# Symmetric attention scores dealt round the row tiles, and two groups of elementwise work moved from VectorE to GpSimd

## The chip, the cores and the metric

One Trainium2 chip; the kernel runs on one core. The metric is the device time of one launch in microseconds (us). The kernel before takes 2606.62 us, the median of three runs (2606.28 to 2608.12).

## The reference

Sixteen graphs of 512 nodes with 384 features each go through a residual network of two blocks. Each block normalises `x`, applies a ReLU, runs two attention layers over the graph's adjacency matrix and adds the result to `x`. Layers 0 and 1 of the kernel are the first block's, layers 2 and 3 the second's.

```python
def layer01(h, wl, b_l, ws, b_s, wr, b_r, g, beta):        # block 1: scores are symmetric
    u = einsum('bid,bjd->bij', h, h) / sqrt(384)
    delta = softmax(u) * adjacency
    attn = delta / (sum(delta, -1) + 1e-10)
    ctx = (attn * upper) @ (h @ wl.T + b_l) + diag(attn) * (h @ ws.T + b_s) \
        + (attn * lower) @ (h @ wr.T + b_r)
    return relu(layernorm(ctx) * g + beta)

def layer23(h, W_left, W_right, W_lin, b_lin, a, b):        # block 2: explicit scores
    u = (h @ (h @ W_left.T).T) on and above the diagonal, (h @ (h @ W_right.T).T) below it, / sqrt(384)
    d = exp(u) * adjacency
    ctx = (d / (sum(d, 2) + 1e-10)) @ (h @ W_lin.T + b_lin)
    return relu(layernorm(ctx) * a + b)
```

## The kernel before

The sixteen graphs are worked in eight pairs; `b` is the graph of the pair (0 or 1) and `l` the layer (0 to 3). A graph's 512 rows are four row tiles of 128 (`NT` = 4), its 384 features three chunks (`NC` = 3). The first pair is written out, pairs two to seven are turns of a hardware loop, the eighth is written out again. An engine runs its own instructions in the order in which `sections` (the list of sections) names them, and semaphores join the engines.

Each product is made of three matmuls on rounded parts: high times high, high times low, low times high (`split_product`, L516). So one job of TensorE on three chunks is nine matmuls. A high part is a rounded copy (ScalarE), a low part is the value less its high part (VectorE, or GpSimd for `hTlo`).

The sections of one graph and layer, with the names of the jobs that TensorE runs in them:

- `T`: `h` is transposed (L560); ScalarE makes `hThi` and `hTf`, GpSimd `hTlo` (L1116).
- `E`, layers 0 and 1: the scores, `U0` to `U3`, one for each row tile, of nine matmuls. The matrix is symmetric, so tile `i` only has the columns from `min(128 i, 256)` on: 512, 384, 256 and 256 columns. ScalarE copies the blocks right of the diagonal out of tile 0 (L744) and two blocks out of tile 1 (L747), and in section `F`, behind job `V0`, `complete_scores` (L545) puts them, transposed, into tiles 1 to 3: five transposes. `E`, layers 2 and 3: `M0` to `M5`, the weights of the scores times `h`.
- `F`, layers 0 and 1: the values `V0` to `V7` on TensorE, while VectorE takes the row maxima (layer 1 only, L828; tile 0's already in `E`), ScalarE the exponentials and VectorE the masks (L915), the low parts of the values (L796) and the parts on the diagonal (`diagonal_parts`, L838 and L841).
- `F` and `H`, layers 2 and 3: jobs `V0`, then `UA` and `UB` for each row tile, then `V1` to `V3`. VectorE picks the scores by the adjacency matrix (L946 to L962), GpSimd adds the diagonal block (L1158), ScalarE takes the exponential (L766), VectorE weighs it (`weigh`, L804), ScalarE makes the high part (`att_hi`, L713) and VectorE the low part (`att_lo`, L800).
- `H`, layers 0 and 1: `HS0` to `HS3`, to which VectorE adds a bias (L981). `D`, layer 1 only: 20 transposes of the attention in five banks (L617).
- `K`: the attention times the values, jobs `C0` to `C3`, and the layer's statistics on VectorE. In layers 2 and 3, `C0` waits before each of its four groups of three matmuls for that tile's high and low parts of attention and values (`rows_ready`).
- `L`: ScalarE normalises (L688). `R`: gain times `n` on VectorE (`gain`, L859), plus the offset on GpSimd (`affine`, L1099), then ReLU and residual on VectorE (L865).

A graph's `R` is not run at once: it is a guest in a later section of the other graph (table `GUEST`). Layer 1's of graph 0 is the guest of section `F` of graph 1 in layer 1, written F(1,1) from here on. Likewise the statistics and the normalisation of the next block's input run beside another section (table `BESIDE`): in F(1,1), F(0,2) and F(1,3). ScalarE's four normalisations of such an input (L682) fill `n`, from which the next `T` transposes.

Eight PSUM banks are handed round the jobs in turn; a job waits until the engine that last read its bank is done.

```python
        to = slice(min(i * P, S - MIN_COLS), S)
        ...
        pe.wait_ge(above_done.sem, above_done.at(e_turn(it, b, l), (b, l, 1)))
        for t in range(1, NT):
            dst = bank[bank_of[("U", b, l, t)]]
            for j in range(min(t, NT - 2)):
                ins = pe.transpose(dst[:, j * P:(j + 1) * P], (upper, lower)[j][:, t - 1 - j, :], ident[:, :])
```

## Time and profile before

| what | value |
|---|---|
| median of three runs | 2606.62 us |
| the profiled execution's own time | 2605.56 us |
| its span in the trace | 2603.8 us |
| TensorE matmuls busy | 2514.2 us, 97% |
| VectorE busy | 1843.9 us, 71% |
| ScalarE busy | 1098.4 us, 42% |
| GpSimd busy | 846.8 us, 33% |
| mean granted TensorE clock | 0.991 |

The time is that of a whole launch; the span runs from the first to the last instruction that the profiler recorded. Busy shares count the time in which at least one instruction of that engine was in progress. Matmuls overlap each other, so a matmul's own duration is longer than its distance to the next one, and a job's cost is read from the starts of its first matmul and of the next job's.

### The profile page before, as it was taken

To read this page: it belongs to the slowest core of one execution; us is meant where nothing else is said; L and a number is where in the kernel's file an instruction comes from. 1 tells how busy PE (TensorE), PEld (TensorE's weight loads), DVE (VectorE), ACT (ScalarE), POOL (GpSimd) and SP (SyncE) were. 2 spreads that over 40 slices of the span, in tenths; PEclk is the share of its full clock that TensorE was granted. 3 is DMA by queue.
4 is the path that set the end of the run, shared out by engine and by line. 5 is a ranking of instruction groups with operands and counts; after the bars stand their busy time and mean duration, and the time that the engine had idled before them with its cause. 6 is when DMAs were issued, how large, how long until landed. Compare 5 with 4: busy or idle time off the path is not lost.

```text
span 2603.8 us, 43142 instructions
## 1 busy us (share of the span) xinstructions
PE 2514.2 (97%) x14496; PEld 2387.0 (92%) x14496; DVE 1843.9 (71%) x4780; ACT 1098.4 (42%) x2093; POOL 846.8 (33%) x1014
## 2 busy tenths in 40 slices
PE   7999999999999999999999999999999999999997
PEld 7998999999999999998999989999899989999897
DVE  4686686866768666786677856778577785777756
ACT  4444444443443444434443444434444443443343
POOL 3234431343313332243321433214332233322333
PEclk9999999999999999999999999999999999999999
DMA  6202141122212222121221212212122021331110
GB/s 213 92 16 100 77 141 64 71 73 66 98 64 78 66 85 80 64 89 58 83 82 61 89 58 100 79 47 89 58 100 98 28 89 58 107 108 35 39 58 25
DMA packets 80952, 200.91 MB, mean 77 GB/s; under 512 B 6480, under 2 KB 39760, under 8 KB 80720
## 3 DMA queue, kind: packets, MB, share of 16 engines
q1 hardware_dynamic: 80720, 197.95, 22.1%
q8 instruction: 129, 2.11, 0.3%
q14 instruction: 103, 0.84, 0.1%
HBM read 171.19 MB, written 26.74 MB: 76 GB/s over the span
## 4 chain that ended last, share of the span: by engine, by line
PE 67%; DVE 15%; issue 8%; ACT 6%; POOL 4%; DVEq 0%; ACTq 0%; POOLq 0%
PE bank L516 64%; PE bank L560 2%; ACT n L682 2%; DVE n L1023 2%; DVE xstats L814 1%; DVE n L1020 1%; DVE hs L859 1%; DVE stats L1034 1%; DVE vlo L796 1%; DVE n L1016 1%; ACT n L688 1%; DVE e L804 1%; POOL hTlo L1116 1%; DVE e L915 1%; POOL hs L1099 1%
## 5 line engine op out<-in xcount | busy, mean ns | idle before, releaser
L516 PE MATMUL bank<-whi,hThi 128*128 128x384 f32 x1536 | 524.6, 342 | 20.3 <-issue 14.2
L516 PE MATMUL bank<-wlo,hThi 128*128 128x384 f32 x1536 | 520.5, 339 | 0.0
L516 PE MATMUL bank<-whi,hTlo 128*128 128x384 f32 x1536 | 520.1, 339 | 0.0
L1116 POOL TENSOR_TENSOR hTlo<-hTf,hThi 128x512 fp32r<-128x512 f32 x192 | 252.8, 1324 | 490.5 <-ACT hTf L731 486.8
L516 PEld LDWEIGHTS bank<-whi,hThi 128*128 128x128 f32 x1536 | 291.5, 190 | 23.9 <-issue 20.1
L516 PEld LDWEIGHTS bank<-wlo,hThi 128*128 128x128 f32 x1536 | 292.0, 190 | 1.4
L516 PEld LDWEIGHTS bank<-whi,hTlo 128*128 128x128 f32 x1536 | 291.8, 190 | 0.0
L735 ACT ACTIVATE vhi<-bank 128x512 fp32r<-128x512 f32 x192 | 113.1, 595 | 377.2 <-PE bank L516 377.2
L516 PE MATMUL bank<-vhi,hThi 128*128 128x256 f32 (+1 forms) x768 | 241.2, 314 | 6.6 <-issue 5.7
L516 PE MATMUL bank<-vhi,hTlo 128*128 128x256 f32 (+1 forms) x768 | 237.3, 309 | 0.0
L516 PE MATMUL bank<-vlo,hThi 128*128 128x256 f32 (+1 forms) x768 | 237.2, 309 | 0.0
L516 PE MATMUL bank<-hThi,wlo 128*128 128x512 f32 x576 | 227.5, 395 | 0.0
L516 PE MATMUL bank<-hTlo,whi 128*128 128x512 f32 x576 | 227.4, 395 | 0.0
L516 PE MATMUL bank<-hThi,whi 128*128 128x512 f32 x576 | 227.4, 395 | 0.0
L516 PE MATMUL bank<-vhi,attThi 128*128 128x386 f32 x640 | 221.6, 346 | 0.0
L516 PE MATMUL bank<-vhi,attTlo 128*128 128x386 f32 x640 | 216.4, 338 | 0.0
L516 PE MATMUL bank<-vlo,attThi 128*128 128x386 f32 x640 | 216.3, 338 | 0.0
L796 DVE TENSOR_TENSOR vlo<-bank,vhi 128x384 fp32r<-128x384 f32 x256 | 140.6, 549 | 102.7 <-ACT vhi L669 102.5
L884 DVE TENSOR_TENSOR vlo<-bank,vhi 128x512 fp32r<-128x512 f32 x192 | 130.6, 687 | 103.5 <-ACT vhi L735 103.2
L766 ACT ACTIVATE e<-e 128x512 f32<-128x512 f32 x128 | 80.8, 631 | 285.5 <-POOL e L1158 285.5
L1158 POOL TENSOR_TENSOR e<-e,lower 128x128 f32<-128x128 f32 x128 | 93.4, 730 | 330.4 <-DVE e L949 184.4
L688 ACT ACTIVATE n<-n,off,rs 128x384 f32<-128x384 f32 x256 | 160.3, 698 | 87.0 <-DVE off L1061 87.0
(132 smaller groups left out, 5981.6 us busy)
## 6 DMA issues: line engine op xcount, KB each, us to landing
whi<-w_kept SPq DMA_DIRECT2D x84, 576.0 KB, 3.9
wlo<-w_kept SPq DMA_DIRECT2D x84, 576.0 KB, 4.9
adjT<-in_adj_t_dram SPq DMA_DIRECT2D x16, 1024.0 KB, 7.6
adj<-in_adj_dram SPq DMA_DIRECT2D x16, 1024.0 KB, 9.6
xin<-in_x_dram SPq DMA_DIRECT2D x32, 384.0 KB, 3.3
out_dram<-x SPq DMA_DIRECT2D x32, 384.0 KB, 3.0
w_kept<-whi SPq DMA_DIRECT2D x12, 576.0 KB, 5.8
w_kept<-wlo SPq DMA_DIRECT2D x12, 576.0 KB, 6.5
```

What stands on the lines that cost most here:

```text
L516: ins = pe.matmul(dst, a, c, start=(k == 0), stop=(k == total - 1))
L560: ins = pe.transpose(dst[:, t * P:(t + 1) * P], n[:, t, i * P:(i + 1) * P], ident[:, :])
L682: act.activation(n[:, t, :], src[:, t, :], ACT.Identity, bias=xvec["off"][:, b, ph, t:t + 1], scale=xvec["root"][:, b, ph, t:t + 1]).then_ ...
L688: act.activation(n[:, t, :], n[:, t, :], ACT.Identity, bias=vecs["off"][:, b, l, t:t + 1], scale=vecs["rs"][:, b, l, t:t + 1]).then_inc(no ...
L735: act.activation(mhi[:, i, :], source_of("M", b, l, i)[:, :], ACT.Copy).then_inc(mhi_done.sem, 1)
L766: act.activation(e[:, t, :], e[:, t, :], ACT.Exp, scale=SCALE).then_inc(exp_done.sem, 1)
L796: dve.tensor_tensor(dst, source_of("V", b, l, i)[:, 0:D], hi.bitcast(F32), ALU.subtract).then_inc(vlo_done.sem, 1)
L804: dve.tensor_tensor(e[:, t, :], e[:, t, :], adjt[b][:, t, :], ALU.mult).then_inc(weighted_done.sem, 1)
L884: dve.tensor_tensor(mlo[:, i, :], source_of("M", b, l, i)[:, :], mhi[:, i, :].bitcast(F32), ALU.subtract).then_inc(mlo_done.sem, 1)
L1023: dve.scalar_tensor_tensor(out=n[:, t, :], in0=bias[:, 1, :], scalar=sums[:, t, 1:2], in1=n[:, t, :], op0=ALU.mult, op1=ALU.add).then_inc( ...
L1116: pool.tensor_tensor(htlo[b][:, c, :], htf[:, relu_done.index[(b, l, c)] % HRING, :], hthi[b][:, c, :].bitcast(F32), ALU.subtract).then_in ...
L1158: pool.tensor_tensor(blk, blk, lower[:, t, :], ALU.add).then_inc(scores_done.sem, 1)
```

## The change

- **Scores.** Table `OWN` deals the ten different blocks of the symmetric matrix round the tiles: tile 0 computes column blocks 0, 1 and 2, tile 1 blocks 1, 2 and 3, tile 2 blocks 2 and 3, tile 3 blocks 0 and 3 (one moving operand of two separate stretches). That is 384, 384, 256 and 256 columns. Table `MIRRORED` lists the six blocks that are transposed into place; tile 0 now needs one too, from tile 3.
- **Copies and waits.** ScalarE makes four copies, one for each tile, and `complete_scores` waits for all four. A new semaphore `own_done` counts the computed tiles; `full["U"]` counts completed ones. Tile 0's maximum and exponential move behind the transposes.
- **Low parts of explicit attention.** `att_lo` goes from VectorE to GpSimd, with the same tensors (four for each graph in layers 2 and 3).
- **Guest's gain.** The four gains of graph 0, layer 1 in F(1,1) go from VectorE to GpSimd, ahead of each offset.
- **Order on VectorE in F of layers 0 and 1.** `diagonal_parts` of layer 1 stand behind all eight low parts; the aggregate of the input that runs beside stands one step earlier, its root on GpSimd too, its offset ahead of the diagonal parts. In H of layers 2 and 3 the last `weigh` stands first.

```diff
+    OWN = [(0, 1, 2), (1, 2, 3), (2, 3), (0, 3)]
+    MIRRORED = [(0, 1), (0, 2), (1, 2), (1, 3), (2, 3), (3, 0)]
...
-                pe.wait_ge(above_done.sem, above_done.at(e_turn(it, b, l), (b, l, 1)))
-                for t in range(1, NT):
+                pe.wait_ge(above_done.sem, above_done.at(e_turn(it, b, l), (b, l, NT - 1)))
+                for t in range(NT):
                     dst = bank[bank_of[("U", b, l, t)]]
-                    for j in range(min(t, NT - 2)):
-                        ins = pe.transpose(dst[:, j * P:(j + 1) * P], (upper, lower)[j][:, t - 1 - j, :], ident[:, :])
+                    for k, (i, j) in enumerate(MIRRORED):
+                        if j == t:
+                            ins = pe.transpose(dst[:, i * P:(i + 1) * P], (upper, lower)[k // NT][:, k % NT, :], ident[:, :])
                     ins.then_inc(full["U"].sem, 1)
...
-                        to = slice(min(i * P, S - MIN_COLS), S)
+                        step = OWN[i][1] - OWN[i][0]
+                        def own(a):
+                            return a.rearrange("p (t q) -> p t q", q=P)[:, OWN[i][0]:OWN[i][-1] + 1:step, :]
                         dst = open_bank(job, it, last)
-                        ins = split_product(dst[:, to], [(hthi[b][:, c, cols], htlo[b][:, c, cols], hthi[b][:, c, to], htlo[b][:, c, to])
-                                                         for c in range(NC)])
+                        split_product(own(dst[:, :]), [(hthi[b][:, c, cols], htlo[b][:, c, cols], own(hthi[b][:, c, :]), own(htlo[b][:, c, :]))
+                                                       for c in range(NC)]).then_inc(own_done.sem, 1)
...
+                    for t in range(NT):
+                        held = [k for k, (i, j) in enumerate(MIRRORED) if i == t]
...
+                        place = (upper, lower)[held[0] // NT][:, held[0] % NT:held[-1] % NT + 1, :]
+                        act.wait_ge(own_done.sem, own_done.at(it, (b, l, t)))
+                        act.activation(place, source_of("U", b, l, t)[:, first * P:(first + len(held)) * P].rearrange("p (j q) -> p j q", q=P),
+                                       ACT.Copy).then_inc(above_done.sem, 1)
...
-                if s == "E" and l in MAXED:
-                    dve.wait_ge(above_done.sem, above_done.at(it, (b, l, 0)))
-                    row_max(b, l, 0, it)
...
                     for t in range(NT):
-                        if guest:
+                        if guest and guest[:2] != (0, 1):
                             gain(guest[0], guest[1], t, guest[2])
...
-                    for t in range(1, NT if l in MAXED else 1):
+                    for t in range(NT if l in MAXED else 0):
                         row_max(b, l, t, it)
...
-                            if i == NT + 2:
+                            if i == NT + 1:
                                 aggregate_x(*beside, x_turn(it, *beside))
...
-                        if l in MAXED and i >= NT:
-                            diagonal_parts(b, l, i - NT, it)
-                    if beside:
-                        offset_x(*beside, x_turn(it, *beside))
+                        if beside and i == 2 * NT - 1:
+                            offset_x(*beside, x_turn(it, *beside))
+                    if l in MAXED:
+                        for t in range(NT):
+                            diagonal_parts(b, l, t, it)
...
-                        if t >= 2:
-                            att_lo(b, l, t - 2, it)
...
                 if s == "H" and not soft:
-                    value_lo(b, l, 1, it)
                     weigh(b, l, NT - 1, it)
-                    att_lo(b, l, NT - 2, it)
-                    value_lo(b, l, 2, it)
-                    att_lo(b, l, NT - 1, it)
-                    value_lo(b, l, 3, it)
+                    for t in range(1, NT):
+                        value_lo(b, l, t, it)
...
+            def att_lo(b, l, t, it):
+                pool.wait_ge(ahi_done.sem, ahi_done.at(it, (b, l, t)))
+                pool.tensor_tensor(atlo[:, t, :], e[:, t, :], athi[:, t, :].bitcast(F32), ALU.subtract).then_inc(alo_done.sem, 1)
...
+                    if (b, l) == (0, 1):
+                        pool.wait_ge(norm_done.sem, norm_done.at(it, (b, l, t)))
+                        pool.tensor_tensor(hs[:, t, :], n[:, t, :], gb[:, 0, :], ALU.mult).then_inc(gain01_done.sem, 1)
+                        pool.wait_ge(gain01_done.sem, gain01_done.at(it, (b, l, t)))
+                    else:
+                        pool.wait_ge(gain_done.sem, gain_done.at(it, (b, l, t)))
                     pool.tensor_tensor(hs[:, t, :], hs[:, t, :], gb[:, 1, :], ALU.add).then_inc(affine_done.sem, 1)
...
-                        if i == 2 * NT - 1 and beside:
+                        if i == 2 * NT - 2 and beside:
                             root_x(*beside, x_turn(it, *beside))
...
+                        if t >= 2:
+                            att_lo(b, l, t - 2, it)
+                if s == "H" and not soft:
+                    for t in range(NT - 2, NT):
+                        att_lo(b, l, t, it)
```

What moves on the engines, at three places. First TensorE, in section `E` of layers 0 and 1, the matmuls of the last chunk of `U3`, `V0` and the transposes behind it, after the change (a shape of 128x2x128 is two separate blocks):

```order
L522 MATMUL bank<-hThi 128x2x128
L522 MATMUL bank<-hTlo,hThi 128x2x128
L522 MATMUL bank<-hThi,hTlo 128x2x128
L522 MATMUL bank<-whi,hThi 128x384
...
L551 MATMUL bank<-ident,lower 128x128
L551 MATMUL bank<-ident,upper 128x128 x4
L551 MATMUL bank<-ident,lower 128x128
```

Before, the first three had the shape 128x256, and the transposes were two from `upper` and then `lower`, `upper`, `lower`.

Second VectorE in F(1,1), before: the gains (`hs<-n,gb`) stand between the first row maximum and the other three, and the diagonal parts between the low parts of the values.

```order
L828 TENSOR_REDUCE rmax<-bank 128x1 [waits full_U,above_done]
L830 TENSOR_SCALAR nmax<-rmax 128x1 [waits max_done]
L859 TENSOR_TENSOR hs<-n,gb 128x384 [waits norm_done,gb_in,adj_in1]
L859 TENSOR_TENSOR hs<-n,gb 128x384 [waits norm_done] x3
L828 TENSOR_REDUCE rmax<-bank 128x1 [waits full_U]
...
L796 TENSOR_TENSOR vlo<-bank,vhi 128x384 [waits vhi_done]
L838 ISA diag_scratch,diag<-e,ident 128x128 [waits diag_done,masked_done]
L838 ISA diag 128x1
L841 TENSOR_TENSOR lower<-e,m_lo 128x128
L851 SCALAR_TENSOR_TENSOR xoff<-xmv,xroot 128x4 [waits xroot_done]
L981 TENSOR_TENSOR hs<-bank,bias 128x384 [waits full_HS,bias_in2]
```

The same place after the change: no gains, four row maxima in a row, and `xoff` ahead of all four diagonal parts.

```order
L831 TENSOR_REDUCE rmax<-bank 128x1 [waits full_U,adj_in1]
L833 TENSOR_SCALAR nmax<-rmax 128x1 [waits max_done]
...
L803 TENSOR_TENSOR vlo<-bank,vhi 128x384 [waits vhi_done] x2
L854 SCALAR_TENSOR_TENSOR xoff<-xmv,xroot 128x4 [waits xroot_done]
L841 ISA diag_scratch,diag<-e,ident 128x128 [waits diag_done,masked_done]
L841 ISA diag 128x1
L844 TENSOR_TENSOR lower<-e,m_lo 128x128
...
L979 TENSOR_TENSOR hs<-bank,bias 128x384 [waits full_HS,bias_in2]
```

Third GpSimd in F(0,2) and H(0,2), after the change; before, the four `e<-e,lower` and the root were all it had there.

```order
L1162 TENSOR_TENSOR e<-e,lower 128x128 [waits right_done] x2
L1091 TENSOR_TENSOR xroot<-xva,half 128x4 [waits xva_done]
L1162 TENSOR_TENSOR e<-e,lower 128x128 [waits right_done]
L1087 TENSOR_TENSOR attTlo<-e,attThi 128x512 [waits ahi_done]
L1162 TENSOR_TENSOR e<-e,lower 128x128 [waits right_done]
L1087 TENSOR_TENSOR attTlo<-e,attThi 128x512 [waits ahi_done] x3
L1120 TENSOR_TENSOR hTlo<-hTf,hThi 128x512 [waits relu_done,hThi_done] x3
```

The low parts now stand in GpSimd's queue between the scores and the `hTlo` of the next `T`.

## Rows read from the trace of the kernel before

**Rows 1.** Page, parts 1 and 4: busy time; the chain by engine.
```profile
PE 2514.2 (97%) x14496; PEld 2387.0 (92%) x14496; DVE 1843.9 (71%) x4780; ACT 1098.4 (42%) x2093; POOL 846.8 (33%) x1014
...
PE 67%; DVE 15%; issue 8%; ACT 6%; POOL 4%; DVEq 0%; ACTq 0%; POOLq 0%
```
**Rows 2.** Waits of PE: waiter and releaser, total us, times, longest us.
```profile
PE bank L560 <- ACT n L682: 25.1, 16, 12.0
PE bank L516 <- issue: 19.9, 6, 5.7
PE bank L516 <- DVE linlo L796: 17.0, 32, 1.5
```
**Rows 3.** Windows, PE alone: U0, U1, transposes of E(1,1). Length, busy (count), clock, DMA.
```profile
1107.36:1109.41 2.05, 2.05 (x10) 1.00 0.03 8
1109.41:1111.00 1.59, 1.59 (x10) 1.00 0.01 5
1114.73:1115.19 0.46, 0.46 (x6) 1.00 0.00 0
```
**Rows 4.** Windows, PE alone: jobs UB2 (one stretch) and UB3 (two), 256 columns each.
```profile
1170.19:1171.25 1.06, 1.06 (x10) 1.00 0.01 1
1172.80:1173.88 1.08, 1.08 (x10) 1.00 0.00 0
```
**Rows 5.** Timeline of H(0,2): ACT, a copy of a value tile out of PSUM.
```profile
1179.87 0.47 ACT L669 ACTIVATE linhi<-bank 128x384 fp32r<-128x384 f32 x1
```
**Rows 6.** Windows, PE alone: D and T of (0,1), then of (1,1); timeline: T(0,2).
```profile
1093.27:1096.68 3.41, 3.41 (x34) 1.00 0.02 5
1132.45:1137.98 5.53, 3.85 (x34) 1.00 0.99 391
...
1136.71 1.53 PE L560 MATMUL bank<-ident,n 128*128 128x128 f32 x12 [1.49 <-ACT n L682]
```
**Rows 7.** Timeline of F(1,1) and H(1,1): DVE, last row ACT. Start, us.
```profile
1114.47 3.63 DVE L859 TENSOR_TENSOR hs<-n,gb 128x384 f32<-128x384 f32 x4
...
1120.38 0.15 DVE L830 TENSOR_SCALAR nmax<-rmax 128x1 f32<-128x1 f32 x1
...
1121.76 0.56 DVE L796 TENSOR_TENSOR vlo<-bank,vhi 128x384 fp32r<-128x384 f32 x1 [1.23 <-ACT vhi L669]
...
1133.96 1.95 DVE L981 TENSOR_TENSOR hs<-bank,bias 128x384 f32<-128x384 f32 x4
...
1134.08 2.50 ACT L682 ACTIVATE n<-x,xoff,xroot 128x384 f32<-128x384 f32 x4 [7.16 <-DVE xoff L851]
```
**Rows 8.** Timeline of F(1,1): POOL, DVE. Then groups by form over the span.
```profile
1115.17 1.22 POOL L1099 TENSOR_TENSOR hs<-hs,gb 128x384 f32<-128x384 f32 x1 [1.80 <-DVE hs L859]
...
1115.55 2.55 DVE L859 TENSOR_TENSOR hs<-n,gb 128x384 f32<-128x384 f32 x2
...
L1116 POOL TENSOR_TENSOR hTlo<-hTf,hThi 128x512 fp32r<-128x512 f32 x192 | 252.8, 1324 | 490.5 <-ACT hTf L731 486.8
...
L800 DVE TENSOR_TENSOR attTlo<-e,attThi 128x512 fp32r<-128x512 f32 x128 | 104.6, 818 | 0.0
...
L804 DVE TENSOR_TENSOR e<-e,adjT 128x512 f32<-128x512 f32 x128 | 87.2, 681 | 0.0
```
**Rows 9.** Windows, PE alone: job C0 of K(0,2), K(1,2) and K(1,3).
```profile
1180.25:1184.96 4.71, 2.91 (x15) 1.00 0.00 0
1222.26:1224.47 2.21, 2.21 (x15) 1.00 0.80 279
1301.13:1304.31 3.18, 2.66 (x15) 1.00 0.93 322
```
**Rows 10.** Timeline of H(0,2): ACT; PE's fourth group of C0.
```profile
1178.83 0.61 ACT L766 ACTIVATE e<-e 128x512 f32<-128x512 f32 x1
1179.35 0.61 ACT L713 ACTIVATE attThi<-e 128x512 fp32r<-128x512 f32 x1
...
1181.56 0.63 ACT L713 ACTIVATE attThi<-e 128x512 fp32r<-128x512 f32 x1 [1.22 <-DVE e L804]
...
1184.38 0.41 PE L516 MATMUL bank<-linhi,attThi 128*128 128x386 f32 x1 [0.30 <-DVE linlo L796]
```

More of the change, by code:

```diff
@@ L175, in occupants @@
         return {j: (k[0], 1 - k[1]) for j, k in before.items() if k}
-    ROW_KEYS = [(b, l, t) for s, b, l in LOOP if l in SOFT and s in "EF" for t in ([0] if s == "E" else range(1, NT))]
+    ROW_KEYS = keys("F", SOFT, NT)
+    OWN = [(0, 1, 2), (1, 2, 3), (2, 3), (0, 3)]
+    MIRRORED = [(0, 1), (0, 2), (1, 2), (1, 3), (2, 3), (3, 0)]
     MAX_KEYS = [(b, l, t) for b, l, t in ROW_KEYS if l in MAXED]
@@ L304, in program @@
         norm_done = signal("norm_done", keys("K", BOTH, NT))
-        gain_done = signal("gain_done", keys("R", BOTH, NT))
+        gain_done = signal("gain_done", [k for k in keys("R", BOTH, NT) if k[:2] != (0, 1)])
+        gain01_done = signal("gain01_done", [k for k in keys("R", BOTH, NT) if k[:2] == (0, 1)])
         affine_done = signal("affine_done", keys("R", BOTH, NT), lead=3)
@@ L653, in _ @@
             pe.wait_ge(const_done, 3)
-            turns(pe, run, [*full.values(), row1_done])
+            turns(pe, run, [*full.values(), own_done])
         def source_of(kind, b, l, i):
```

29 lines of the change are left out of this document (8 added, 21 removed).

## The prediction

> **What bounds the kernel now.** I read the page first. TensorE is busy 97% of the span and makes up 67% of the chain that ended last, VectorE 15% of it [rows 1]. So there are two ways to save time: less TensorE work, at its full price, and shorter stalls of TensorE, up to what they last. The reader is to see in the view of waits that the stalls are small and few in kind [rows 2]: TensorE waits 25.1 us in 16 times for ScalarE's normalised input (12.0 of it once, at the very start), 17.0 us in 32 times for the low parts of the values (`linlo`), and 19.9 us in 6 times for nothing that is shown, which is the jump of the hardware loop and weights of the first pair. The change touches the first two kinds. All other work of VectorE, ScalarE and GpSimd is hidden, so taking it off an engine is worth nothing except just ahead of these two waits. Then I read TensorE job by job, and at each stall the other engines' order of time.
>
> **Part A, the scores.** They are made 32 times (16 graphs, layers 0 and 1). The nine matmuls of 512 columns take 2.05 us, nine of 384 take 1.59 [rows 3]. Tile 0 goes from the one to the other, tiles 1 to 3 keep their widths: 0.46 us less. A sixth transpose is added; five take 0.46 us [rows 3], and the first matmul behind them starts late, so I take 0.11 for one. Net 0.35 us, times 32: **11.2 us less**. Tile 3's operand is now two separate blocks, and so is its place in the bank. A moving operand in two stretches costs nothing here: UB3, of two, takes 1.08 us and UB2, of one, 1.06 [rows 4]. For the destination no row exists; the nearest, UB3, says nothing lost, the far bound is that it costs like 384 columns, 1.59 for 1.08, which would turn A into 5 us more.
>
> Where the cover is: TensorE now waits for ScalarE's fourth copy, of tile 3. Behind U3 comes V0, nine matmuls of 384, 1.59 us [rows 3]; the copy has 128 columns and takes less than a copy of 384, 0.47 us [rows 5]. That leaves about 0.8 us, and I cost the wait at nothing. On ScalarE the other graph's normalisation is queued behind that fourth copy. In F(1,1) and its like the normalisation waits for the statistics of `K`, which come later than U3 anyway; at the loop's jump, where they come earlier, it is delayed by a bit over 1 us, and the jump (about 3 us of idle TensorE, rows 2's "issue") hides it. The exponential of tile 0 moves behind the transposes; V4 is the first that waits for its bank, three jobs or 4.7 us later, so that is hidden too.
>
> **Part B, F(1,1) to K(1,1), once a pair.** From the start of `D` to the end of `T` the graph 0 takes 3.41 us, graph 1 5.53: 2.12 us of stall, 1.49 of it for `n` [rows 6]. Its cause is VectorE, which works from the gains to the last bias at 1135.91 with one pause of 1.23 us [rows 7]. The four gains take 3.63 us and the three maxima behind them 2.43 (1118.10 to 1120.53), 0.81 each. After the change four maxima start when the transposes are through (1115.19 now [rows 3], less 0.35, and 0.2 until the result is seen: about 1115.1) and end at 1118.35, 2.2 us sooner; ScalarE's exponentials follow one behind another, so I let the first low part start 1.9 us sooner than 1121.76. Against that stands GpSimd. It now works from 1114.5, when VectorE's gains begin today, on eight operations of 1.22 us [rows 8], to about 1124.3. While it ran one, VectorE's gains took 1.28 us each (2.55 for two) where the two ahead of them took 1.08 together [rows 7, 8]: an operation with two inputs in SBUF stands still until GpSimd's ends. Two masks and a residual or two are caught like that, up to 0.7 each; I take 1.5 us. So the last bias ends at 1135.91 - 1.9 + 1.5 = 1135.5 instead of 1135.91. `n` is no longer last: its offset is now ahead of the diagonal parts, and ScalarE's four (2.50 us [rows 7]) end before 1135. What is late next is that bias, whose bank `T`'s last four transposes need, and then VectorE's five low parts of `D` at 0.6 each. C0's fifth group then comes about 1.4 us sooner than now, 0.35 of it already counted in A. I take 1.0 us a pair, **8 us**. Bounds: nothing (the lock takes all that the gains gave) and 2.3 us a pair, 18 us (the whole stall and the late C0).
>
> **Part C, C0 of K(0,2).** It takes 4.71 us against 2.21 in K(1,2), which has no stall [rows 9]: 2.50 lost. The last group starts at 1184.38, released by `linlo` [rows 10], so without a stall it would be 1181.9. After the change: the exponential of tile 3 ends at 1179.44 as before, `weigh` (0.68 [rows 8]) is now VectorE's next and ends at 1180.2, and ScalarE's last high part can start right behind the value copy that ends at 1180.34 instead of at 1181.56 [rows 5, 10]; it ends at 1180.97. GpSimd's low parts: `attTlo<-e,attThi` has the shape and types of `hTlo`, which takes it 1.32 us, against 0.82 on VectorE [rows 8]. Tile 2's high part is there at 1179.96, so tile 2's low part ends at 1181.4, tile 3's at 1182.7, and the group starts at 1182.9: 1.5 us saved, 1.0 left, now for GpSimd. Here a rule speaks against the change. The Trainium skill (GPSIMD Engine Reference, When to use GPSIMD) leaves elementwise work to VectorE, since GpSimd is about twice as slow on two inputs. The trace agrees: 1.32 against the 0.68 of `weigh`, of the same size. By the rule's factor two, as an estimate, tile 3's low part would come 0.1 us later and C be 10 us. In the first pair the stall is smaller; in all **11 us**. Bounds: 0 and 18.5 us.
>
> **Part D, C0 of K(1,3).** 3.18 us against 2.21 [rows 9]: 0.97 lost, by the same chain. The same 1.5 us covers all of it: **8 us** over eight pairs, 0 at worst. In K(1,2) and K(0,3) no normalisation of 2.50 us stands ahead of the last exponential, so the chain is early, and GpSimd's 1.3 us in place of 0.7 is hidden.
>
> What goes off VectorE elsewhere (the other low parts), the moved maxima and diagonal parts of graph 0 in layer 1, and `hTlo` behind the low parts on GpSimd I cost at nothing: TensorE has no stall there, and ScalarE needs over 2 us for the copies and the first `hThi` before GpSimd is wanted. No DMA and no wait of SP changes.
>
> **Sum.** 11.2 + 8 + 11 + 8 = 38 us. The profiled execution took 2605.56 us (its span 2603.8 and 1.8 around it), 1.1 under the median. 2605.6 - 38 = 2567.6, by the median 2568.6. I say **2569**.
>
> **Rivals.**
>
> *1. Only A is real (2594).* GpSimd's slower work and the lock give back what B, C and D save, because the same chain only changes hands. For it: VectorE's low parts cost 0.82 there, GpSimd's 1.32. Against: the chain of C0 also loses two positions in VectorE's queue. Time: 2605.6 - 11.2. Chance 0.14.
>
> *2. Slower by the lock (2612 to 2628).* Place: H of layers 2 and 3, four times a pair. If GpSimd starts tile 2's low part just before the last `weigh`, this one stands still for up to 1.3 us, the high part behind it too, and the last low part is queued behind: 1.3 + 0.5 (one more exchange) + 0.6 (1.32 for 0.68) = 2.4 us later than in my working. K(0,2) and K(1,3) would then be 0.9 us worse than now. K(1,2) and K(0,3) have at most 2.50 less 1.0 in hand; I take 1.2, so they lose 1.2 each. That is 4.2 us a pair, 34 in all; less A's 11, with B at nothing, 2628, and with half of it caught 2612. It decides from 1.4 us a pair on. Against: `weigh` can start at 1179.5 and tile 2's high part is only there at 1179.96, so `weigh` is first. Chance 0.07. The Trainium skill has the mechanism as a rule (SBUF — State Buffer, Who interferes with whom): a VectorE instruction with two SBUF inputs and a GpSimd instruction that reads SBUF exclude each other, and the second fully blocks until the first is done. By that rule, the trace's gains of 1.28 us agree.
>
> *3. Tile 3's split destination costs (2585).* A becomes -5 instead of 11. Chance 0.05.
>
> *4. Every stall goes (2551).* B at 18, C at 18.5, D at 8, A at 11: 55 us. It needs the lock to cost little and GpSimd's low parts to overlap. Chance 0.10.
>
> **How the numbers follow.** My forecast (2556 to 2584) has 0.60, the rivals 0.14, 0.07, 0.05 and 0.10, and 0.04 is left for about no change. A measurement of this kernel tells 0.2%, 5 us, from nothing. Faster by more: 0.60 + 0.14 + 0.05 + 0.10 = 0.89; within: 0.04; slower: 0.07. The range 2551 to 2596 takes in the forecast, rivals 1 and 3 and the near half of 4, and leaves out some 0.16.
>
> **What would show it.** A: tile 0's nine matmuls at 1.6 us, U3 at 1.1, six transposes at 0.55, no wait of TensorE for ScalarE's copies. B: no gains in VectorE's row of F(1,1), masks there longer than 0.7 us while GpSimd works, the wait of `T` for `n` gone from the view of waits and some 1 us of waiting for VectorE's bias left. C: C0 of K(0,2) at about 3.2 us, released by GpSimd's `attTlo`; D: C0 of K(1,3) at 2.2. I am wrong if a wait of TensorE for ScalarE appears behind V0, if U3 takes 1.6, or if C0 of K(1,2) and K(0,3) grows beyond 2.3 us.

## The result, and the profile after

The changed kernel takes 2571.96 us, the median of four runs (2568.04 to 2573.57), against 2606.45 for the kernel before beside it: ratio 0.9866, 95% interval 0.9849 to 0.9883. The profiled execution took 2572.92 us, its span is 2571.2. Forecast were 2569 and faster. The number is near; of its four terms, that of the scores came out at about half of what was forecast.

The page of the changed kernel, parts 1 and 4:

```profile
PE 2502.4 (97%) x14528; PEld 2392.6 (93%) x14528; DVE 1753.9 (68%) x4620; ACT 1109.3 (43%) x2157; POOL 1053.0 (41%) x1174
...
PE 81%; issue 7%; DVE 6%; ACT 4%; POOL 2%; DVEq 0%; ACTq 0%; POOLq 0%
```

Against [rows 1], 206 us of work moved to GpSimd, VectorE lost 90, and its share of the chain fell from 15% to 6%. The waits of TensorE (waiter and releaser, total us, times, longest):

```profile
PE bank L522 <- issue: 22.9, 12, 5.5
PE bank L566 <- ACT n L688: 12.2, 2, 11.9
PE bank L623 <- DVE hs L979: 5.3, 8, 1.0
PE bank L522 <- POOL wlo L1083: 4.1, 1, 4.1
```

Of the wait for `n` (25.1 us in 16 waits, [rows 2]) only two at the start are left, the 17.0 us behind `linlo` are gone (what C0 of K(0,2) still waits is put down to issue, hence twelve waits of that kind for six), and the bias of `HS` now holds `D4` eight times, 0.7 us each. A wait that I didn't expect is the last: for the low part of the first weights, 4.1 us where the kernel before has 2.1.

Windows of the changed kernel, TensorE alone (length, busy and count, clock, DMA): U0, U3 and the transposes of E(1,1); then `D` with `T` of (1,1); then all from U0 of E(1,1) to `T`(0,2); then C0 of K(0,2) and of K(1,3).

```profile
1094.73:1096.32 1.59, 1.59 (x11) 1.00 0.04 10
1098.94:1100.02 1.08, 1.08 (x11) 1.00 0.00 0
1101.60:1102.18 0.58, 0.58 (x8) 1.00 0.00 0
1119.43:1124.14 4.71, 4.02 (x33) 1.00 1.01 381
1094.73:1122.42 27.69, 27.10 (x171) 1.00 0.26 91
1166.00:1169.26 3.26, 2.92 (x16) 1.00 0.00 0
1285.34:1287.56 2.22, 2.22 (x16) 1.00 0.88 282
```

The first three are as forecast [rows 3, 4]: 0.46 off, nothing for the split destination, 0.11 for the sixth transpose. `D` and `T` fell from 5.53 to 4.71 [rows 6], C0 from 4.71 to 3.26 and from 3.18 to 2.22 [rows 9]. The fifth is the one to keep in mind. In the kernel before it runs from 1107.36 [rows 3] to 1136.71 [rows 6], 29.35 us.

VectorE in F(1,1) of the changed kernel, start and length:

```profile
1107.03 0.68 DVE L914 TENSOR_TENSOR e<-e,adj 128x512 f32<-128x512 f32 x1
1107.63 0.55 DVE L803 TENSOR_TENSOR vlo<-bank,vhi 128x384 fp32r<-128x384 f32 x1
1108.10 1.04 DVE L914 TENSOR_TENSOR e<-e,adj 128x512 f32<-128x512 f32 x1
1109.06 1.39 DVE L868 SCALAR_TENSOR_TENSOR x<-hs,xin 128x384 f32<-128x384 f32 x1
...
1114.78 0.54 DVE L868 SCALAR_TENSOR_TENSOR x<-hs,xin 128x384 f32<-128x384 f32 x1
```

And GpSimd in the same stretch:

```profile
1105.92 1.04 POOL L1099 TENSOR_TENSOR hs<-n,gb 128x384 f32<-128x384 f32 x1
1107.03 1.55 POOL L1103 TENSOR_TENSOR hs<-hs,gb 128x384 f32<-128x384 f32 x1
1108.55 1.49 POOL L1099 TENSOR_TENSOR hs<-n,gb 128x384 f32<-128x384 f32 x1
```

The mutual lock is there. The mask that starts together with GpSimd's operation at 1107.03 takes 0.68, and GpSimd's is drawn out to 1.55 from 1.04; the mask that starts in the middle of it takes 1.04; and the residual behind that one, in the middle of GpSimd's next, takes 1.39, where it takes 0.54 once GpSimd is done with the gains. `vlo`, which has one operand in PSUM, stays at 0.55. The rule that the prediction took from the Trainium skill (SBUF — State Buffer, Who interferes with whom) describes this, and these rows agree with it.

### The profile page after: what moved, and what is told of

It reads as the page before. It is cut to its first block, busy times and chain, and to the rows that moved or that the text cites. A ratio compares the mean times of both kernels' runs of the same rounds, so it can differ in the third digit from the quotient of the medians.

```text
span 2571.2 us, 43303 instructions
## 1 busy us (share of the span) xinstructions
PE 2502.4 (97%) x14528; PEld 2392.6 (93%) x14528; DVE 1753.9 (68%) x4620; ACT 1109.3 (43%) x2157; POOL 1053.0 (41%) x1174
## 4 chain that ended last, share of the span: by engine, by line
PE 81%; issue 7%; DVE 6%; ACT 4%; POOL 2%; DVEq 0%; ACTq 0%; POOLq 0%
PE bank L522 78%; PE bank L566 3%; DVE e L914 1%; POOL hTlo L1120 1%; ACT n L694 1%; ACT e L699 1%; DVE n L1018 1%; ACT attThi L784 1%; PE bank L551 1%; DVE n L1015 1%; ACT n L688 1%; DVE x L868 1%; DVE vlo L803 1%; DVE stats L1029 0%; POOL rs L1174 0%
## 5 line engine op out<-in xcount | busy, mean ns | idle before, releaser
L522 PE MATMUL bank<-whi,hThi 128*128 128x384 f32 x1536 | 525.6, 342 | 23.8 <-issue 16.2
```

The lines of the kernel that those rows point to most:

```text
L522: ins = pe.matmul(dst, a, c, start=(k == 0), stop=(k == total - 1))
```

## The experiments

Twelve kernels ran, in three groups of four, each group on one chip beside the kernel before, five rounds each; the changed kernel's first measurement is a group of its own. The columns behind the ratio are worked out from the starts of TensorE's jobs in each trace, as means over the eight pairs: from U0 of E(1,1) to `T`(0,2), from there to C1 of K(1,1), and C0 of K(0,2) and of K(1,3). The last column is the mean, over the five places where the hardware loop jumps back, of the stretch from U0 of E(0,0) to V4 of F(0,0). All in us.

| kernel | median | ratio to before, 95% | U0 to T(0,2) | T(0,2) to C1 | C0 K(0,2) | C0 K(1,3) | at the jumps |
|---|---|---|---|---|---|---|---|
| before | | 1 | 29.37 | 4.24 | 4.53 | 3.18 | 17.1 |
| changed | 2571.96 | 0.9866 (0.9849 to 0.9883) | 27.76 | 4.64 | 3.09 | 2.20 | 18.0 |
| changed, run again | 2559.37 | 0.9843 (0.9829 to 0.9856) | 27.75 | 4.64 | 3.10 | 2.20 | 15.3 |
| scores only | 2609.90 | 1.0023 (1.0013 to 1.0033) | 30.23 | 4.58 | 4.44 | 3.18 | 16.7 |
| no scores | 2565.44 | 0.9854 (0.9839 to 0.9869) | 27.78 | 4.64 | 3.10 | 2.20 | 15.8 |
| gains on VectorE | 2578.32 | 0.9908 (0.9892 to 0.9923) | 29.08 | 4.65 | 3.10 | 2.20 | 16.3 |
| old order in F | 2575.22 | 0.9897 (0.9882 to 0.9912) | 28.85 | 4.41 | 3.08 | 2.20 | 16.2 |
| low parts on VectorE | 2593.05 | 0.9964 (0.9950 to 0.9978) | 27.76 | 4.64 | 4.59 | 3.18 | 16.7 |
| the same, last weighting first | 2566.90 | 0.9864 (0.9849 to 0.9879) | 27.77 | 4.64 | 3.38 | 2.20 | 15.7 |
| scores only, (1,1) as before | 2603.46 | 1.0007 (0.9998 to 1.0016) | 29.36 | 4.40 | 4.60 | 3.17 | 16.4 |
| changed, (1,1) and (0,0) as before | 2558.38 | 0.9832 (0.9819 to 0.9846) | 27.75 | 4.64 | 3.10 | 2.20 | 16.3 |
| before, U1 of (1,1) whole | 2602.42 | 1.0000 (0.9991 to 1.0009) | 29.36 | 4.24 | 4.52 | 3.18 | 16.4 |
| last low part on VectorE | 2567.89 | 0.9867 (0.9852 to 0.9882) | 27.94 | 4.65 | 3.23 | 2.21 | 16.0 |
| blocks below on GpSimd | 2566.26 | 0.9861 (0.9846 to 0.9876) | 28.08 | 4.60 | 3.10 | 2.20 | 16.1 |

The changed kernel itself came out at 0.9866 and at 0.9843. So a difference of ratios from two groups says nothing below some 0.25%, 6 us. The job distances of these two traces agree to 0.02 us; smaller things are read from them, but each is from one execution, and a single pair in which TensorE ran at 1.2 GHz for a while moves a mean by up to 0.2 us.

**The scores alone.** The other parts of the diff are left out:

```diff
-    ROW_KEYS = [(b, l, t) for s, b, l in LOOP if l in SOFT and s in "EF" for t in ([0] if s == "E" else range(1, NT))]
+    ROW_KEYS = keys("F", SOFT, NT)
+    OWN = [(0, 1, 2), (1, 2, 3), (2, 3), (0, 3)]
+    MIRRORED = [(0, 1), (0, 2), (1, 2), (1, 3), (2, 3), (3, 0)]
...
-                if s == "E" and l in MAXED:
-                    dve.wait_ge(above_done.sem, above_done.at(it, (b, l, 0)))
-                    row_max(b, l, 0, it)
```

> The kernel before with the scores' part of the change alone: the blocks dealt round the tiles, four copies, six transposes. Theory E (the scores save 0.47 us in each of 32 jobs U0, 15 us, and cost about 9 us where the loop turns, since the transposes now come later in a stretch at half clock): the time falls by 5 to 8 us, to about 2600, and the stretch from U3 to V0 and the transposes behind it are as long at the loop's jump as in the changed kernel (12 to 13 us from U3's start to V3's, against 10.9 before). Rival (the cost at the jump comes from another part, such as GpSimd's or VectorE's new order): it falls by 13 to 15 us, to about 2592, and that stretch stays at 10.9 us. My prediction had 11.2 us for this part, 2595.

Neither: 1.0023, slower than the kernel before, the interval above 1. U0 is 0.46 shorter in every section, 15 us in all, and the time is up by 6. The jumps are no place for it: 16.7 us against 17.1. The waits of TensorE in this kernel:

```profile
PE bank L564 <- ACT n L686: 25.9, 14, 13.1
...
PE bank L621 <- DVE vlo L801: 4.4, 8, 0.6
PE bank L520 <- POOL wlo L1089: 4.1, 1, 4.1
...
PE bank L621 <- DVE hs L982: 2.5, 8, 0.4
```

and its window from U0 of E(1,1) to `T`(0,2):

```profile
1112.24:1142.41 30.17, 27.77 (x171) 1.00 0.28 101
```

TensorE has 0.35 us less to do there and needs 0.8 us more. Why, the timeline of the same stretch shows (ScalarE, GpSimd, VectorE; start, length, operation, in brackets the idle time and who ended it):

```profile
1117.24 1.01 POOL L1166 TENSOR_TENSOR rs<-vb,half 128x4 f32<-128x4 f32 x1 [9.98 <-DVE vb L1051]
...
1118.29 0.16 DVE L1062 SCALAR_TENSOR_TENSOR off<-mv,rs 128x4 f32<-128x4 f32 x1 [1.12 <-POOL rs L1166]
1118.49 2.51 ACT L692 ACTIVATE n<-n,off,rs 128x384 f32<-128x384 f32 x4 [0.47 <-DVE off L1062]
1119.30 3.67 DVE L864 TENSOR_TENSOR hs<-n,gb 128x384 f32<-128x384 f32 x4 [0.85 <-ACT n L692]
...
1122.90 0.68 DVE L833 TENSOR_REDUCE rmax<-bank 128x1 f32<-128x512 f32 x1
```

VectorE's queue to F(1,1) begins with the statistics of graph 0, that is where K(0,1) ends and U0 begins. The offset of graph 0 is there 6.05 us after U0 (1118.29 - 1112.24). Shorter scores bring nothing of this forward. The four gains follow, and only then the maxima, of which tile 0's now stands here; before, it filled a gap while `n` was being made. That is some 0.8 us more in VectorE's queue, and TensorE gets it at the end, as the waits on lines L621 and L564.

The 4.58 us from there to C1 is another matter. Six pairs have 4.2 to 4.3, as before, and two have 5.6; in those TensorE was granted the full clock for only a part. The windows from `T`(0,2) to C1 of such a pair and of one of the others:

```profile
498.61:504.23 5.62, 5.62 (x27) 0.70 0.68 272
1142.41:1146.63 4.22, 4.22 (x27) 1.00 0.77 314
```

That makes 2.8 us of the kernel's loss. In the kernel before no pair has it, though the wait for `n` ahead of it is as long (1.49 us); why it comes in two pairs of eight here I can't say.

**More work for TensorE in that section.** If this holds, TensorE's time in E(1,1) is free, in the kernel before too:

```diff
-                        to = slice(min(i * P, S - MIN_COLS), S)
+                        to = slice(0 if (b, l, i) == (1, 1, 1) else min(i * P, S - MIN_COLS), S)
```

> The kernel before with more work for TensorE: in the scores of graph 1, layer 1, tile 1 computes all 512 columns instead of 384 (the block left of the diagonal is overwritten by its transpose, as without it). Theory (TensorE's time in that section is free, since T(0,2) waits for a chain that starts when K(0,1) ends and has nothing to do with the scores' columns): U1 there takes 2.05 instead of 1.59 us, 3.7 us over eight pairs, but the distance from U0 to T(0,2) stays at 29.4 us and the time at that of the kernel before, within 1.5 us. Rival (the 0.46 us is paid): 3 to 4 us slower, the distance 29.8.

Ratio 1.0000. The windows of U1 and of the whole distance in this kernel:

```profile
1109.41:1111.46 2.05, 2.05 (x11) 1.00 0.01 4
1107.36:1136.69 29.33, 27.90 (x170) 1.00 0.29 103
```

U1 is 0.46 us longer, V0 comes later by that, `T`(0,2) doesn't. Columns of this section cost nothing, so there is nothing to save in them.

**Scores alone, without that section.** Graph 1 of layer 1 keeps the old scheme (`KEPT = {(1, 1)}`), with tile 0's maximum in section `E`:

```diff
+    KEPT = {(1, 1)}
+    ROW_KEYS = [(b, l, t) for s, b, l in LOOP if l in SOFT and s in "EF"
+                for t in (([0] if (b, l) in KEPT else []) if s == "E" else range(1 if (b, l) in KEPT else 0, NT))]
+    def own_of(b, l):
+        return [(0, 1, 2, 3), (1, 2, 3), (2, 3), (2, 3)] if (b, l) in KEPT else [(0, 1, 2), (1, 2, 3), (2, 3), (0, 3)]
```

> The kernel with the scores' part alone, but graph 1 of layer 1 keeps the old scheme (tile 0 whole in section E, its maximum taken there). Theory M (in F(1,1) VectorE is the bound up to C0, so the maximum of tile 0, now behind the transposes, delays everything: V0 to C0 grew from 24.8 to 26.5 us and C0 from 2.9 to 3.9, 2.7 us a pair, 21 in all): the time falls by 15 to 19 us against the scores-only kernel's 2609.9, to 2591 to 2595, under the kernel before by 8 to 12. Rival (the loss comes from six transposes and four copies wherever they are, or from the clock at the jump): 2 to 5 us less than the scores-only kernel, still no faster than the kernel before.

The place is right, the size was wrong. The distance is back from 30.23 to 29.36, that of the kernel before: 0.87 us a pair, 7 us. The one behind it went from 4.58 to 4.40 because one pair instead of two ran at 1.2 GHz for a part there; the others have 4.2 to 4.3 in both kernels. I had taken 2.7 from a single pair. The time fell by 0.16% and not below the kernel before, nearer to what the rival says than to the theory's 15 to 19 us. In the three sections that are still dealt, 24 jobs by 0.35 should give 8.4 us. Of these the start takes 2.0, and F(0,1), H(0,1), T(0,2) and K(0,2) give back some 4.4 between them in small waits, which I didn't follow further.

**The change without the scores.**

> The changed kernel without the scores' part: everything that went to GpSimd and the new orders stay, scores as before. Theory E: 5 to 8 us above the changed kernel, 2577 to 2580. Rival (the edge's cost comes from the other parts): 13 to 15 us above it, 2585 to 2587, with the slow stretch at the jump still there. In F(1,1) the wait of T for the bias should stand as in the changed kernel or be shorter, since tile 0's maximum is again taken in section E.

Neither: 0.9854 lies between the two values of the changed kernel. The distance U0 to `T`(0,2) is 27.78 with the old scores and 27.76 with the new, though U0 to V0 is 5.79 and 5.29: in this section the whole scores' part is worth 0.02 us. ScalarE shows why, first with the old scores (U0 at 1093.39), then in the changed kernel (U0 at 1094.73):

```profile
1099.63 2.51 ACT L690 ACTIVATE n<-n,off,rs 128x384 f32<-128x384 f32 x4 [2.01 <-DVE off L1055]
...
1104.69 1.24 ACT L671 ACTIVATE vhi<-bank 128x384 fp32r<-128x384 f32 x3
```

```profile
1100.97 2.51 ACT L694 ACTIVATE n<-n,off,rs 128x384 f32<-128x384 f32 x4 [0.47 <-DVE off L1056]
...
1106.04 1.25 ACT L675 ACTIVATE vhi<-bank 128x384 fp32r<-128x384 f32 x3
```

In both, the normalisation of graph 0 starts 6.24 us after U0, when its offset is there; the four exponentials stand behind it without a pause, and the first value is rounded 11.3 us after U0. From there VectorE's queue runs to the last bias. The chain begins where K(0,1) ends; what follows the offset is VectorE's gains in the kernel before and ScalarE's exponentials here, but in neither do the scores' columns enter.

Outside the eight stretches from U0 of E(0,0) to V4, the changed kernel is 5.8 us shorter than this one, nearly all of it in the two sections E(1,0) and E(0,1) with what follows them; of the stretches, the two without a jump or a start give another 0.8, and the start costs 1.9. So the scores' part is worth 4.7 us in the changed kernel, and what it does at the five jumps, some 2 us by its matmuls, can't be told from one execution to the next. The wait for the first weights:

```profile
PE bank L518 <- POOL wlo L1082: 2.1, 1, 2.1
```

So the 2.0 us more at the start belong to the scores. ScalarE rounds the first weights behind section `E`, hence behind its fourth copy, and GpSimd's low part of the weights waits for that.

**Dealt only where it can pay.** The changed kernel with `KEPT = {(1, 1), (0, 0)}`:

> The changed kernel, with the old scheme of scores in graph 1 of layer 1 and in graph 0 of layer 0 (the one whose transposes come right behind the loop's jump); the other two sections are dealt. Theory: each dealt section away from the jump is worth 0.35 us a pair, 5.6 us in all less 1.2 us that F(0,1) gave back: 4 to 5 us under the kernel without the scores' part (2565.4), so 2560 to 2562. Rival (dealing is worth nothing anywhere, since what follows waits for VectorE or ScalarE): 2564 to 2567.

0.9832, the fastest kernel measured here. Outside the eight stretches its jobs take 5.9 us less than without the scores' part, more than the 4 to 5 expected, so the rival falls. It is no more than the changed kernel's 5.8 either. What it has ahead of that one is the start, 17.8 us for 20.8. Against the changed kernel's better result, 0.9843, the gain is within what two groups can tell.

**What the gains are worth, and the order in F.** First the four gains go back to VectorE:

```diff
                     for t in range(NT):
-                        if guest and guest[:2] != (0, 1):
+                        if guest:
                             gain(guest[0], guest[1], t, guest[2])
```

> The changed kernel with the four gains of graph 0, layer 1 back on VectorE. Theory L (the port that VectorE and GpSimd share gives back what the four gains of 3.6 us freed, so that only the new order, which takes n out of T's waits, is worth anything): within 3 us of the changed kernel, 2569 to 2575, and VectorE's last bias of F(1,1) ends at about the same distance from V0 (23 us). Rival (the moved gains carry part B): 8 to 16 us slower than the changed kernel, 2580 to 2588, and the wait for that bias grows by 1 to 2 us a pair.

The rival. The distance grows by 1.32 us, 10.6 in all, and the ratio by 0.42% over the changed kernel's first value. The view of TensorE's waits names the place:

```profile
PE bank L621 <- DVE hs L977: 12.8, 8, 1.6
```

The bias is waited for 12.8 us where the changed kernel has 5.3. The lock doesn't give back all that the gains freed. Then the old order, with the gains on GpSimd:

```diff
-                            if i == NT + 1:
+                            if i == NT + 2:
                                 aggregate_x(*beside, x_turn(it, *beside))
...
-                        if beside and i == 2 * NT - 1:
-                            offset_x(*beside, x_turn(it, *beside))
-                    if l in MAXED:
-                        for t in range(NT):
-                            diagonal_parts(b, l, t, it)
+                        if l in MAXED and i >= NT:
+                            diagonal_parts(b, l, i - NT, it)
+                    if beside:
+                        offset_x(*beside, x_turn(it, *beside))
```

> The changed kernel with VectorE's old order in section F: the diagonal parts of layer 1 between the low parts, the aggregate and the offset of the input that runs beside at their old places. Theory (the distance from U0 to T(0,2) is VectorE's and ScalarE's chain; with the gains on GpSimd it went from 30.2 in the scores-only kernel to 27.8, of which gains 1.3 and order the rest): the distance grows by about 1.1 us a pair, 9 us in all, T waits for n again, and the time is 0.990 of before. Rival (with the gains gone, n comes early enough in the old order too): within 3 us of the changed kernel.

As the theory says: 28.85, 1.10 us more, and `T` waits for `n` again:

```profile
PE bank L566 <- ACT n L688: 24.7, 15, 11.9
```

In the same group it stands 0.54% over the changed kernel, 14 us. By the traces 8.8 of it come from the distance and 4.8 from the jumps (16.2 against 15.3, five times); behind `T`(0,2) 1.8 are given back (4.41 against 4.64), and some 5 are spread over F(0,1), H(0,1), F(0,2) and H(0,2). With both the gains' move and the new order the distance is 1.1 to 1.3 shorter than with either one. Up to C1 the order is worth less, 0.86 us a pair by the means and 0.7 in the pairs that ran at the full clock, since the low parts of `D` are then last; the gains' move keeps its 1.3.

**What the low parts on GpSimd are worth.** All of `att_lo` back on VectorE, at its old places:

```diff
                         if t >= 1:
                             weigh(b, l, t - 1, it)
+                        if t >= 2:
+                            att_lo(b, l, t - 2, it)
```

> The changed kernel with the low parts of explicit attention back on VectorE, in their old places. Theory (parts C and D are this move and nothing else): C0 of K(0,2) back at 4.7 us and C0 of K(1,3) at 3.2, and the stall between V3 and T in H(0,2) back at 0.57: 11.5 + 7.8 + 2 = 21 us slower, about 2593. Rival (a part of what I saw there came from elsewhere, for instance from the new order in F): less than 15 us slower, with C0 of K(0,2) below 4.2.

As the theory says: 0.9964 against 0.9866, 25 us; both C0 are back at their old length, which with the stretch from V3 to `T` makes 21. (In K(0,2) of three pairs the granted clock also fell to 0.86, which cost 1.5 us each.) But this also puts back the order of section `H`. So the same kernel with one line moved:

```diff
                 if s == "H" and not soft:
-                    value_lo(b, l, 1, it)
                     weigh(b, l, NT - 1, it)
+                    value_lo(b, l, 1, it)
                     att_lo(b, l, NT - 2, it)
```

> The changed kernel with explicit attention's low parts on VectorE, as in the kernel that puts them back, but with the last weighting first in section H. Theory (in C0 of K(0,2) about half of the gain is the order and half that the low parts run on another engine): C0 of K(0,2) at 3.9 to 4.3 us and of K(1,3) at 2.6 to 2.8, 8 to 11 us above the changed kernel. Rival 1 (order alone does it): 3.3 and 2.2, within 2 us of the changed kernel. Rival 2 (the engine alone does it): 4.7 and 3.2, 21 us above it.

Nearly rival 1. C0 of K(1,3) is at 2.20 by the order alone, C0 of K(0,2) at 3.38. The window of the second:

```profile
1165.64:1169.19 3.55, 2.91 (x16) 1.00 0.00 0
```

and the timeline at the same place:

```profile
1164.85 0.69 DVE L811 TENSOR_TENSOR e<-e,adjT 128x512 f32<-128x512 f32 x1 [1.18 <-ACT e L773]
...
1165.62 0.62 ACT L719 ACTIVATE attThi<-e 128x512 fp32r<-128x512 f32 x1
...
1166.22 0.68 DVE L807 TENSOR_TENSOR attTlo<-e,attThi 128x512 fp32r<-128x512 f32 x1
```

The weighting starts as soon as the exponential is there, and the high part right behind it: that is the gain. In the changed kernel the low parts are then GpSimd's:

```profile
1165.78 2.53 POOL L1087 TENSOR_TENSOR attTlo<-e,attThi 128x512 fp32r<-128x512 f32 x2 [1.31 <-ACT attThi L719]
```

Two of them in a row take 2.53 us, 1.9 times VectorE's 0.68 each, and save 0.28 us a pair in C0. Another 0.20 lies between V3 and `T` of H(0,2) (1.84 against 1.64), which the kernels without the gains' move or the new order in F lack too: 3.8 us in all, for 171 us of work on GpSimd. Measured in one group: 0.21% between the two kernels, about as much as their intervals leave open.

**Two attempts to go on.** The last tile's low part back to VectorE, and the blocks below the diagonal of layer 1 on to GpSimd:

```diff
                     for t in range(1, NT):
+                        if t == NT - 1:
+                            att_lo(b, l, NT - 1, it)
                         value_lo(b, l, t, it)
```

> The changed kernel with the low part of the last row tile (of four) in explicit attention back on VectorE, behind the second value's low part. Theory (after the change C0 of K(0,2) waits for GpSimd's queue, two low parts of 1.3 us one behind the other: 1165.8 to 1168.3): C0 of K(0,2) falls from 3.25 to about 2.7 us, 4 to 5 us in all; the others' C0 stay at 2.2. Rival (the port: VectorE's low part can't start before GpSimd's of tile 2 ends and is then as late): no change, within 1 us.

```diff
                             pool.tensor_tensor(upper[:, i, :], diagonal(e)[i], m_up[:, :], ALU.mult).then_inc(upper_done.sem, 1)
+                            pool.tensor_tensor(lower[:, i, :], diagonal(e)[i], m_lo[:, :], ALU.mult).then_inc(lower1_done.sem, 1)
```

> The changed kernel with four more small products a graph of layer 1 (the block below the diagonal, 128 by 128) moved from VectorE to GpSimd. Theory (VectorE's chain bounds F(1,1) up to T(0,2)): D(1,1) and T(0,2) shrink by 0.4 to 1 us a pair, 3 to 8 us in all. Rival (what GpSimd does longer there locks VectorE's masks and low parts by as much): within 2 us of the changed kernel.

Both theories fell. In the first kernel C0 of K(0,2) went from 3.10 up to 3.23, and not for the rival's reason. Its fourth group, and VectorE and GpSimd ahead of it:

```profile
1164.92 1.29 POOL L1094 TENSOR_TENSOR attTlo<-e,attThi 128x512 fp32r<-128x512 f32 x1 [1.32 <-ACT attThi L720]
...
1166.62 0.68 DVE L808 TENSOR_TENSOR attTlo<-e,attThi 128x512 fp32r<-128x512 f32 x1
1167.22 0.55 DVE L804 TENSOR_TENSOR linlo<-bank,linhi 128x384 fp32r<-128x384 f32 x1
...
1167.92 0.42 PE L523 MATMUL bank<-linhi,attThi 128*128 128x386 f32 x1 [0.30 <-DVE linlo L804]
```

GpSimd's low part ended at 1166.21, so VectorE's met no lock: it takes its 0.68. But it stands ahead of the third value's low part, which is thereby last. Like the kernel with all low parts on VectorE, this one also takes 1.84 us from V3 to `T` in H(0,2) and not 1.64. Its distance to `T`(0,2) is 0.18 longer, in a section that the edit doesn't touch; why, I can't say.

In the second kernel the distance to `T`(0,2) went from 27.76 up to 28.08, and the wait for the bias from 5.3 to 7.5 us. Four small products of 0.28 us less for VectorE, and it is 0.3 later. VectorE's timeline has both reasons:

```profile
1113.24 0.81 DVE L870 SCALAR_TENSOR_TENSOR x<-hs,xin 128x384 f32<-128x384 f32 x1
...
1119.45 0.29 DVE L842 CUSTOM_DVE_ANT_0 diag_scratch<-e,ident 128x128 f32<-128x128 f32 x1
...
1119.89 0.29 DVE L842 CUSTOM_DVE_ANT_0 diag_scratch<-e,ident 128x128 f32<-128x128 f32 x1
```

Two residuals take 0.81 and 0.77 us beside GpSimd's longer work, where the changed kernel has 0.55 and 0.54: the rival's reason, on other operations than it names. And the four parts on the diagonal follow each other at 0.44 us, with the small product between them (in the changed kernel) or without it (here), so that only the last of the four products is saved.

**The jumps of the loop.** The changed kernel's first trace has 17.1 to 18.6 us at each. So it ran again:

> The changed kernel once more, to see whether what its first profile showed at the loop's five jumps belongs to the kernel: 17.1 to 18.6 us from U0's start to V4's, where every kernel that shares its code there had 14.9 to 17.0. If it belongs to the kernel, the five stretches are again 17 us and more. If it belongs to the execution (rival), they lie anywhere between 15 and 18, the median of the times stays at 0.987 of before all the same, and nothing at the jumps is to be charged to the change.

The rival in its main point, though the median came out at 0.9843 and not at 0.987, and two of the stretches at 14.7. The granted clock over windows of 13.5 us at the five jumps is 0.87, 0.87, 0.75, 0.75 and 0.75 in the first profile, 0.87 and four times 1.00 in the second. The windows at the second and third jump (length, busy, clock), first profile and then second:

```profile
980.60:994.10 13.50, 9.95 (x56) 0.87 0.16 37
1297.10:1310.60 13.50, 10.44 (x52) 0.75 0.17 39
```

```profile
979.60:993.10 13.50, 10.68 (x70) 1.00 0.15 37
1294.00:1307.50 13.50, 11.30 (x73) 1.00 0.09 31
```

TensorE is idle for 2.2 to 3.6 us of each of the ten. In the first profile it ran at 1.2 GHz for a part of every window, in the second of one. The two spans differ by 13.5 us, the five stretches by 13.5. So that is the whole difference between the two executions of one kernel. It is no accident of single launches: the four runs of the first measurement (2568.0 to 2573.6) all lie above the five of the second (2559.2 to 2564.2), while the medians of the kernel before are 2606.45 and 2602.11. What sets it, and whether the change makes a kernel more open to it, no run here shows.

## Why the prediction was right, and where it was not

Outside the jumps both profiles of the changed kernel agree. The eight stretches from U0 of E(0,0) to V4 (five of them at jumps, one at the start) sum to 128.9 us before, 135.1 and 121.5 after; the rest fell by 38.9 and 38.8 us. The forecast sum of 38 holds 2.8 for scores inside those stretches, so it is 35.4 for the rest. The total of 38 was luck in two ways. By what happened at the jumps, the same kernel gained 34.5 us against the kernel before in one measurement and 42.7 in the other, to either side of it. And A's shortfall was made up by B and by 4 us that stand nowhere in the prediction.

**Part A failed, at the step "Net 0.35 us, times 32: 11.2 us less".** Measured: 4.7 us, with the five jumps left out, where the forecast has 9.5 for the same places. The job's cost was right, and so was the free split destination; TensorE never waits for the fourth copy behind V0. What failed is to count the saving in all four sections. In the kernel before, TensorE waits 1.5 us for `n` at the end of (1,1) [rows 6], which is the working of part B itself. What is saved ahead of such a wait is only waited longer. The chain that ends this wait begins where K(0,1) ends, ahead of U0. U0 to `T`(0,2) is 27.76 with dealt scores and 27.78 without, and 0.46 us more work there came at no cost. In E(1,0) and E(0,1) the part is worth 0.40 and 0.35 a pair, as forecast, and so it is in E(0,0) where no jump or start is near. The start costs 2.0 us, by a wait of the weights for ScalarE's copies that I had not looked for. Alone, with the gains still on VectorE, the part makes the kernel 0.23% slower (0.13 to 0.33); there the moved maximum adds 0.8 us a pair, which the prediction put at nothing. In (1,1) parts A and B were 1.35 us a pair together and came to 1.21, so the error hardly shows in the sum; what is wrong there is the share put to the scores.

**Part B, forecast 8, measured 9.7 us.** `T`(0,2) comes 1.61 us sooner a pair, 12.9; C0 behind it is later by 0.40, 3.2, as the low parts of `D` are then last. The prediction names them, and has C0's fifth group 1.4 us sooner; it came 1.2 sooner. `n` left the waits, and the wait for the bias came: 0.7 us for "some 1 us". The first low part of the values came 2.6 sooner from U0 and 2.1 from V0 (1.9 forecast), but the last bias ends 28.5 us behind U0 in both kernels. GpSimd's operations took 2.1 us of that, where I had put in 1.5: three masks took 1.04, 1.04 and 0.90 for 0.68, two residuals 1.39 and 0.82 for 0.55. The rest went in small pieces. What is won is that `n` is no longer last. Undone one by one, the gains' move is worth 1.3 us a pair of the distance to `T` and the order 1.1 (0.7 up to C1), each with the other in place.

**Part C, forecast 11, measured 11.5; part D, forecast 8, measured 7.8 us.** Times of C0 were 3.26 for "about 3.2" and 2.22 for 2.2 (the 3.26 is put down to issue and not to `attTlo`, but GpSimd's last low part ends at 1168.31, later than all else that the fourth group at 1168.65 needs); C0 of K(1,2) and K(0,3) stayed at 2.21 and 2.22. The working has the cause: `weigh` is VectorE's next, and the high part follows at once. What the text credits to the move to GpSimd is mostly this order: 1.21 of 1.49 us in K(0,2), all of it in K(1,3). The rule weighed there, the Trainium skill's (GPSIMD Engine Reference, When to use GPSIMD), that elementwise work is left to VectorE, is borne out for `att_lo`: 1.9 times as long for 3.8 us gained. It isn't for the gains: `hs<-n,gb` takes 1.04 alone on GpSimd, and its move saved 10.6 us.

**Not in the prediction:** 2.1 us between V3 and `T` in H(0,2), whose last 0.2 us a pair come only with all three moves in place, for a reason that I didn't follow, and some 2 us in small pieces of F(0,1) and F(0,2), not followed either.

**The rivals.** 1 said that only A is real; A was the least real of the four. 2, the lock in `H`, didn't show: K(1,2) and K(0,3) are as they were, since the weighting is ahead of GpSimd's low part, as argued against it. 3 fell with U3 at 1.08 us. 4 would have needed the 0.9 us a pair that are left in C0 of K(0,2), no wait for the bias, and A in full.

## What to carry to other kernels

Before crediting time saved on the busiest engine, look for the next place where it waits, and where the chain that releases it begins. If the chain begins ahead of the saving, the saving is waited away; adding work of the same size there shows it in one run. When a change both reorders a queue and moves work to another engine, try the order alone first: here one line gave 17.5 of the 21 us, and the move took 171 us of GpSimd's time for the last 4.

## What the runs showed of the hardware

Behind a loop's jump, at which TensorE is idle for 2.2 to 3.6 us, it may or may not run at 1.2 GHz for a while: over a window of 13.5 us the granted clock was 0.87 or 0.75 at all five jumps in one execution, and 1.00 at four of five in another of the same kernel. That made 13.5 us between the two, a third of what the change saved. A ratio from one group of runs that is compared with one from another carries this.

VectorE and GpSimd lengthen each other's operations with two operands in SBUF, in both directions: masks from 0.68 to 1.04 us, residuals from 0.54 to 1.39, GpSimd's from 1.04 to 1.55. Four small products moved from VectorE to GpSimd made VectorE 0.3 us a pair later in this way, and saved it only one of the four, as the operation that stayed goes at 0.44 us a piece with the product or without.
